# Rotary and differential attention in 32-row strips, with a second, transposed score matmul

### What is the reference?

```python
x = x + L0_attn_a(layernorm(x)); x = x + L0_ffn(layernorm(x))
x = x + L0_attn_b(layernorm(x)); x = x + L0_ffn(layernorm(x))     # attn_b: "differential"
x = x + L1_attn_a(layernorm(x)); x = x + L1_ffn(layernorm(x))
x = x + L1_attn_b(layernorm(x)); x = x + L1_ffn(layernorm(x))     # attn_b: "rope"

def L0_attn_b(x):       # 16 heads; two causal softmax maps per head, q and k of width 8, v of width 16
    q, k, v = x @ Wq + bq, x @ Wk + bk, x @ Wv + bv               # k and v: 8 heads, each used twice
    probs = softmax(causal(q * 8 ** -0.5 @ k.T))                  # [B, 16, 2, T, T]
    attn = (probs[:, :, 0] - lam * probs[:, :, 1]) @ v
    attn = attn * rsqrt(mean(attn * attn) + eps) * g_subln * (1 - LAMBDA_INIT)
    return attn @ Wo + bo

def L1_attn_b(x):       # 16 heads of width 16
    q, k, v = rope(x @ Wq.T), rope(x @ Wk.T), x @ Wv.T
    return softmax(causal(q @ k.T / 4)) @ v @ Wo.T
```

### Which lines change?

`build_strips` replaces `build_small_attention` for the differential and rope stages; splat keeps the old function. The 16 heads lie in groups of 4, one head per strip of 32 partitions. A unit is one group (and one of the two maps) of one batch; it has 12 lanes, three kinds by 4 heads. For each lane the scores are computed once with queries on the output rows, only for the row maximum, which VectorE takes after adding a mask held in SBUF and writes into q's rows as an extra feature. A second matmul, with keys on the output rows, computes the scores minus that maximum; small matmuls add the causal mask; ScalarE takes the exponential and writes it where the value matmul reads it. The row sum comes from a column of ones in v. In the differential stage each map is multiplied with the values by itself, and the two outputs are combined. A plan of slots, unrolled over all batches, sets the place of every projection, transpose and output. Score matmuls take float32.

```diff
+S_BANKS, E_BANKS, M_BANKS = (0, 1, 2), (3, 4, 5), (6, 7)
+LANES = 12
+QUERY_LANES = (((3, 0),), ((2, 0), (0, 3 * P)), ((1, 0),))
+KEY_LANES = (((0, 0),), ((1, 0), (3, 3 * P)), ((2, 0),))
+LANE_AT = (0, T, 2 * T)
+LANE_WIDTH = (T, T, T // 2)
+KEY_AT = (0, T, 2 * T, T + 3 * P)
+LIVE = 2 * T + T // 2
...
+    two = kind != "rope"
+    maps = 1 + two
+    QH = ins[f"{kind}_wq"].shape[-1]
+    KH = ins[f"{kind}_wk"].shape[-1]
+    VH = ins[f"{kind}_wv"].shape[-1]
+    kv_repeat = D // VH
+    dk = KH // H1
+    per_batch = NG * maps
+    units = B * per_batch
+    groups = B * NG
+    span = LANES * maps
+    lanes = units * LANES
+    E_LAG = span + 6
+    V_LAG = LANES + E_LAG + 2
+    ROWS_LAG = V_LAG + 2
+    RMS_LAG = ROWS_LAG + 5
+    OUT_LAG = ROWS_LAG + (8 if kind == "differential" else 2)
+    def batch_slot(b):
+        return b * per_batch * LANES
+    MOMENTS, NORMED, FIRST_T, PROJECT = (-44, -42, -38, -34) if not two else (-60, -57, -52, -48)
+    wide = lambda n: range(n * NT // 512)
+    plan = []
+    for b in range(B):
+        start = batch_slot(b)
+        plan += [(start + FIRST_T + k, "xT", b, k) for k in range(KD)]
+        at = start + PROJECT
+        for what, n in (("q", QH), ("k", KH), ("v", VH)):
+            for part in wide(n):
+                plan.append((at, what, b, part))
+                at += 2
+        for g in range(NG):
+            first = start + g * span
+            plan.append((first - 9, "q strip", b, g))
+            plan += [(first - 7 + 2 * i, f"k strip {i}", b, g) for i in range(maps)]
+            plan.append((first + span + 4, "q2 strip", b, g))
+        out = (per_batch * (b + 1) - 1) * LANES + OUT_LAG
+        for at in range(per_batch):
+            u = b * per_batch + at
+            plan += [(u * LANES + V_LAG, "values", b, at), (u * LANES + ROWS_LAG, "rows", b, at)]
+        plan += [(out + k, "oT", b, k) for k in range(KD)]
+        plan += [(out + 2 + half, "y", b, half) for half in range(2)]
+    plan.sort(key=lambda f: f[0])
+    number = {f[1:]: n for n, f in enumerate(plan)}
+    first_slot = batch_slot(0) + MOMENTS
+    last_slot = plan[-1][0]
...
+        def unit_of(lane):
+            u, at = divmod(lane, LANES)
+            return u, at // HG, at % HG
+        def group_of(u):
+            return u // per_batch, u % per_batch // maps, u % maps
...
+            def fill(what, b, part):
+                n = number[what, b, part]
+                bank = m_bank(n)
+                if n >= 2:
+                    wait_drained(pe, *plan[n - 2][1:])
+                if what == "xT":
+                    pe.wait_ge(norm.xn_ready.sem, norm.xn_ready.at(b, NT))
+                    last = to_columns(bank, lambda t: c.xn[:, t, part * P:(part + 1) * P])
+                elif what in ("q", "k", "v"):
+                    if (what, part) == ("q", 0):
+                        wait_drained(pe, "xT", b, KD - 1)
+                    last = project(bank, what, part)
+                elif what in ("q strip", "q2 strip"):
+                    if what == "q strip":
+                        wait_drained(pe, "q", b, wide(QH)[-1])
+                    else:
+                        after(pe, max_ready, (b * NG + part + 1) * span)
+                    tile = lambda t: q_rows[:, b % 2, t, part * HG:(part + 1) * HG, :].rearrange("p h d -> p (h d)")
+                    last = to_columns(bank, tile)
+                elif what.startswith("k strip"):
+                    wait_drained(pe, "k", b, wide(KH)[-1])
+                    shift = STEP - STEP * int(what[-1])
+                    at = shift + part * P
+                    last = to_columns(bank, lambda t: k_rows[:, b % 2, t, at:at + P])
+                elif what == "values":
+                    last = values(bank, b, part)
+                elif what == "rows":
+                    wait_drained(pe, "values", b, part)
+                    u = b * per_batch + part
+                    last = to_columns(bank, lambda t: ovT[:, u % 2, t * P:(t + 1) * P])
+                elif what == "oT":
+                    if kind == "differential":
+                        after(pe, group_done, (b + 1) * NG)
+                    else:
+                        wait_drained(pe, "rows", b, per_batch - 1)
+                    last = to_columns(bank, lambda t: attn[:, b % 2, t, part * P:(part + 1) * P])
+                else:
+                    if part == 0:
+                        wait_drained(pe, "oT", b, KD - 1)
+                    if "bo" in loads:
+                        nc.tensor.matmul(bank, c.ones[:, :], held["bo"][:, :], start=True, stop=True)
+                    for t in (2 * part, 2 * part + 1):
+                        for k in range(KD):
+                            last = nc.tensor.matmul(bank[:, (t % 2) * D:(t % 2 + 1) * D],
+                                                    attnT[:, k, t * P:(t + 1) * P], held["wo"][:, k, :],
+                                                    start=("bo" not in loads and k == 0), stop=(k == KD - 1),
+                                                    skip_group_check=True)
+                last.then_inc(m_filled.sem, 1)
+            def scores(lane):
+                u, lane_kind, j = unit_of(lane)
+                b, g, m = group_of(u)
+                if lane % span == 0:
+                    wait_drained(pe, f"k strip {maps - 1}", b, g)
+                if lane >= len(S_BANKS):
+                    after(pe, max_ready, lane - len(S_BANKS) + 1)
+                rows = slice(STRIP * j, STRIP * j + STEP * m + dk)
+                s = b * NG + g
+                for i, at in QUERY_LANES[lane_kind]:
+                    last = nc.tensor.matmul(c.bank[:, S_BANKS[lane % len(S_BANKS)], at:at + (i + 1) * P],
+                                            q_strip[rows, s % 2, i * P:(i + 1) * P], k_strip[m][rows, s % 3, 0:(i + 1) * P],
+                                            start=True, stop=True)
+                last.then_inc(s_filled.sem, 1)
+            def shifted_scores(lane):
+                u, lane_kind, j = unit_of(lane)
+                b, g, m = group_of(u)
+                if lane % span == 0:
+                    wait_drained(pe, "q2 strip", b, g)
+                if lane >= len(E_BANKS):
+                    after(pe, exp_done, lane - len(E_BANKS) + 1)
+                rows = slice(STRIP * j, STRIP * j + STEP * m + dk + 1)
+                s = b * NG + g
+                for i, at in KEY_LANES[lane_kind]:
+                    nc.tensor.matmul(c.bank[:, E_BANKS[lane % len(E_BANKS)], at:at + T - i * P],
+                                     k_strip[m][rows, s % 3, i * P:(i + 1) * P], q2_strip[rows, s % 2, i * P:T],
+                                     start=(at == 0), stop=False, skip_group_check=True)
+            def hide_future(lane):
+                u, lane_kind, j = unit_of(lane)
+                rows = slice(STRIP * j, STRIP * (j + 1))
+                for i, at in KEY_LANES[lane_kind]:
+                    for part in range(NT):
+                        first = at + part * STRIP
+                        last = nc.tensor.matmul(c.bank[:, E_BANKS[lane % len(E_BANKS)], first:first + STRIP],
+                                                future[rows, part, :], eye[rows, :],
+                                                start=False, stop=True, skip_group_check=True)
+                last.then_inc(e_filled.sem, 1)
+            def values(bank, b, part):
+                u = b * per_batch + part
+                g = part // maps
+                after(pe, exp_done, LANES * (u + 1))
+                for i in range(NT):
+                    for j in range(HG):
+                        last = nc.tensor.matmul(bank[STRIP * j:STRIP * (j + 1), i * P:T],
+                                                v_rows[:, b % 2, i, (g * HG + j) // kv_repeat, :],
+                                                pT[:, u % 2, j, KEY_AT[i]:KEY_AT[i] + T - i * P],
+                                                start=(i == 0), stop=(i == NT - 1))
+                return last
+            for slot in range(first_slot, last_slot + 1):
+                if 0 <= slot < lanes:
+                    scores(slot)
+                if 0 <= slot - E_LAG < lanes:
+                    shifted_scores(slot - E_LAG)
+                if 0 <= slot - E_LAG - 1 < lanes:
+                    hide_future(slot - E_LAG - 1)
+                for f in due(slot):
+                    fill(*f)
...
+            def exponentials(lane):
+                u, lane_kind, j = unit_of(lane)
+                after(act, e_filled, lane + 1)
+                if u >= 2 and lane % LANES == 0:
+                    after(act, m_filled, number[("values", *divmod(u - 2, per_batch))] + 1)
+                width = LANE_WIDTH[lane_kind]
+                nc.scalar.activation(pT[:, u % 2, j, LANE_AT[lane_kind]:LANE_AT[lane_kind] + width],
```

(334 more changed lines are left out.)

### Where does the old version spend its time?

How to read it: one execution, slowest core, us unless ns; L and a number is a source line. 1 busy time by engine, 2 the same in 40 slices (tenths; PEclk the granted TensorE clock), 3 DMA queues, 4 the chain that set the end, 5 groups by cost and what they waited for, 6 DMA issues and landing times. The chain is left out here.

```text
span 4140.9 us, 58182 instructions
## 1 busy us (share of the span) xinstructions
PE 3419.5 (83%) x17932; PEld 2077.1 (50%) x18036; DVE 2365.6 (57%) x5760; ACT 1637.8 (40%) x4696; POOL 666.1 (16%) x1752
## 2 busy tenths in 40 slices
PE   8999999976676776557777778899996777799998
PEld 5656565644443444244545545444444555444444
DVE  4444444554867868468779795333336666533333
ACT  2333333321856758028577583100005666210000
POOL 0000000010635437105143342000000000000000
PEclk9999999986977878569899998999998999999999
DMA  2111111100000000010000001122110000112211
GB/s 67 49 34 46 40 46 40 46 25 11 2 2 2 2 2 1 5 39 2 2 2 1 2 2 49 16 43 43 31 13 12 1 0 0 49 20 42 43 31 31
DMA packets 33275, 92.03 MB, mean 22 GB/s; under 512 B 4708, under 2 KB 9956, under 8 KB 30440
## 3 DMA queue, kind: packets, MB, share of 16 engines
q1 hardware_dynamic: 29928, 80.43, 8.2%
q0 software_dynamic: 3072, 8.39, 0.7%
HBM read 69.93 MB, written 2.10 MB: 17 GB/s over the span
## 5 line engine op out<-in xcount | busy, mean ns | idle before, releaser
L1829 ACT ACTIVATE moe_silu<-bank 128x512 f32<-128x512 f32 x64 | 38.3, 598 | 738.9 <-PE bank L1724 738.9
L1116 ACT ACTIVATE differential_probs<-bank,differential_neg_max 128x128 f32<-128x128 f32 (+3 forms) x512 | 269.6, 540 | 70.6 <-DVE differential_neg_max L1310 68.0
L1005 PE MATMUL bank<-causal,ident_bf 128*128 128x128 bf16 x1280 | 280.3, 229 | 19.0 <-ACT rope_probs L1116 5.6
L696 DVE COPY big_pT<-bank 128x128 f32<-128x128 f32 (+3 forms) x256 | 125.8, 491 | 290.0 <-PE bank L546 288.9
L1116 ACT ACTIVATE splat_probs<-bank,splat_neg_max 128x128 f32<-128x128 f32 (+3 forms) x512 | 270.8, 545 | 42.0 <-DVE splat_neg_max L1310 40.4
L639 ACT ACTIVATE big_probs<-bank,big_neg_max 128x128 f32<-128x128 f32 (+3 forms) x256 | 134.5, 528 | 336.2 <-DVE big_neg_max L683 336.2
L523 PE MATMUL bank<-x_normed_T,big_w 128*128 128x512 f32 x512 | 250.6, 614 | 0.0
L1310 DVE TENSOR_REDUCE differential_neg_max<-bank 128x1 f32<-128x128 f32 (+3 forms) x512 | 226.0, 483 | 37.4 <-PE bank L1005 35.6
L1310 DVE TENSOR_REDUCE splat_neg_max<-bank 128x1 f32<-128x128 f32 (+3 forms) x512 | 225.8, 482 | 35.7 <-PE bank L1005 35.2
L1717 PE MATMUL bank<-moe_xeT,moe_w 128*128 128x512 f32 x512 | 236.8, 605 | 0.0
L1014 PE MATMUL bank<-ident,differential_probs 128*128 128x128 f32 x640 | 144.3, 332 | 95.7 <-DVE differential_probs L1316 95.5
(11 more groups left out here) (354 smaller groups left out, 8039.9 us busy)
## 6 DMA issues: line engine op xcount, KB each, us to landing
big_w<-in_big_w SPq DMA_DIRECT2D x64, 449.0 KB, 3.2
moe_w<-in_moe_w SPq DMA_DIRECT2D x16, 1248.0 KB, 5.7
moe_rep<-moe_softT SPq DMA_DIRECT2D x128, 128.0 KB
big_wo<-in_big_wo POOLq DMA_DIRECT2D x64, 128.0 KB, 2.3
moe_sw<-in_moe_shared SPq DMA_DIRECT2D x2, 1088.0 KB, 5.8
x_resid<-in_x SPq DMA_DIRECT2D x1, 2048.0 KB, 8.4
out<-x_resid SPq DMA_DIRECT2D x1, 2048.0 KB, 7.5
splat_pT<-in_splat_pos SPq DMA_DIRECT2D x1, 1024.0 KB, 7.4
```

What stands on the lines that cost most here:

```text
L1005: nc.tensor.matmul(c.bank[:, bank, i * P:width], c.ident_bf[:, :], c.causal[:, :], start=False, stop=True).then_inc(s_filled[m].sem, 1)
L1116: nc.scalar.activation(probs[m][:, n % (LAG + 1), 0:width], c.bank[:, 2 * m + n % DEEP, 0:width], ACT.Exp, bias=neg_max[m][:, n:n + 1], ac ...
```

### How long did it take before?

| what | us |
|---|---|
| median of 3 runs | 4137.73 |
| the profiled execution's own time | 4142.54 |
| its span | 4140.9 |
| PE busy | 3419.5 (83%) |
| VectorE (DVE) busy | 2365.6 (57%) |
| ScalarE (ACT) busy | 1637.8 (40%) |
| GpSimd (POOL) busy | 666.1 (16%) |
| mean granted TensorE clock, share of full speed | 0.912 |

### What was expected?

TensorE, priced highest at 1.2 us per lane, 1.3 with stalls, sets the pace: 576 x 1.3 = 749 us plus about 55 for ends, 804 against 1129, 325 less; predicted 3810 us, range 3680 to 3970.

### Faster or slower?

Change in run time: +2.2%.

The kernel became slower: 4230.53 us, the median of 4 runs (4219.58 to 4236.46), against 4137.61 us in the same session. The ratio is 1.0225, with a 95% interval of 1.0205 to 1.0244. The forecast was 3810 us.

A forecast was written before the change was run, and what follows sets the result against it.

The forecast's parts named there:

- the risk: Differential and rope stages: row strips run one after the other, 4330 us in all; chance of slower 0.11.
- the price of TensorE: Both stages: scores, shifted scores and mask 0.6 to 0.7 us per lane plus full-width fills 0.5, together 1.2.
- 1.3 with stalls: Both stages: us taken per lane, with fills that stall the three-bank rings; 576 lanes give 749 us.
- Its strip part: Both stages, TensorE: scores, shifted scores and mask, about 0.6 to 0.7 us per lane if row strips overlap.
- Strips overlap: Both stages, TensorE: row strips overlap as column strips do, where four 512-column matmuls took 1.07 us together.
- The rival: Both stages: row strips in turn, 2.2 us per lane with mask and fills, 4330 us in all; chance of slower 0.11.
- The other engines: Both stages, per lane: VectorE 1.05 us for maxima, drains and finishing; ScalarE 0.85 us for exponentials and drains.
- 55 us: Both stages: time added for their first fills and last tails, about 55 us together.
- Full-width fills: Both stages, TensorE: full-width work among the strips, priced at 0.5 us per lane.

### Why was the prediction wrong?

The forecast was 325 us less; the kernel took 93 us more. The mechanism that it named as the risk (strips one after the other) didn't come true. The step that failed is the price of TensorE: 1.2 us for each of the 576 lanes (a lane is the two score matmuls of one head for up to 512 columns, with their mask and a share of the other matmuls), 1.3 with stalls. Its strip part was read from 10 us of the kernel before in which the granted clock was 1.00, and no term of the sum carries the clock. In the middle parts of the two stages 531 lanes took 1005 us, 1.89 us a lane, at a clock of 0.65 and 0.71. Times the clock that is 1.27 us, an estimate that takes all of it as TensorE's cycles: at the full clock the lane was priced nearly right.

- **The main cause: TensorE's clock.** The change puts most of TensorE's time into matmuls that feed 8 to 25 of the array's 128 rows. The granted clock fell from 0.80 to 0.65 in the differential stage and from 0.92 to 0.71 in the rope stage, with TensorE busy for 94% of both. With the same matmuls fed with zeros up to 32 rows, and not one column more or less, the clock was 0.79 and 0.92 and the kernel took 4035.8 us instead of 4230.5: 195 us, more than the whole loss, and faster than before the change (ratio 0.9762). With only the shifted of the two score matmuls on 32 rows it took 4154.2 us, at 0.70 and 0.79. This is shown. How rows, columns and overlap together set the clock stays open: one added matmul a lane that feeds all 128 rows left it at 0.63 and 0.71.
- **What the skill says of it.** The Trainium skill, in "TensorE: Matmul & The Clock Gate", Part 1, says that "the default state is throttled, and activity releases the throttle". If busy time is taken as activity, a TensorE that never rests would have run at full clock, which was the forecast's silent assumption. The trace differs: from 1355 to 1360 us TensorE was busy for 5.00 of 5 us at a clock of 0.50. The measurement decides; here it also depended on how many rows each matmul fed.
- **Strips overlap: right, but less than priced.** The forecast took over from column strips, where four matmuls of 512 columns took 1.07 us together, that row strips overlap as well, and set 0.6 to 0.7 us a lane for scores, shifted scores and mask. With 32 rows and at the full clock, the lanes of 512 columns come every 0.95 us where nothing of full width stands between them; in turn their four passes would be about 1.75 (an estimate from the 0.11 us per 128 columns of the transposes before). The average lane has 427 columns, so about 0.8 us if the time goes with the columns, also an estimate. The rival, 2.2 us a lane and 4330 us in all, had the strips in turn; the measured time came within 100 us of it, for another reason.
- **The other engines: right.** VectorE was priced at 1.05 us a lane and ScalarE at 0.85; they were busy for 0.90 and 0.70 (520 and 403 us over 576 lanes). That they would get far less to do is so, and it bought nothing, because TensorE had become the one that all waited for.
- **The rest of the miss, with the rows filled up to 32.** Both stages then took 1021 us where 804 was forecast. In their middle parts, 361 and 172 lanes took 540 and 280 us, 1.54 us a lane instead of 1.3: 127 us more. Most of that is again the clock, which was 0.83 and 0.98 in these parts; times the clock they would be about 448 and 274 us, 1.36 us a lane, an estimate that takes all of it as TensorE's cycles. In the differential part all 15 falls of the clock came right after waits of TensorE of about 0.6 us, nearly all for VectorE's maxima; no run took these waits away, so that they cause the falls isn't shown. The starts and ends took 201 us for the other 43 lanes, where 55 us and 43 x 1.3 were taken: 90 us more. At the start TensorE was busy for only 8.8 of the first 25 us and ran at 0.59.
- **Full-width fills among the strips were priced too low.** Projections, transposes, values and output kept TensorE busy, added up by their lines, for 402 us in the run with 32 rows (0.70 us a lane, 0.5 was forecast). Part of that is the clock: times the stages' clocks of 0.79 and 0.92 it is about 0.59, an estimate. Fills can cost overlap as well: one added full-height matmul per lane, about 0.33 us of work (an estimate from the 0.22 us that such a matmul took at the full clock before), cost 0.90 us, and with it each lane ran by itself. The Trainium skill, in "TensorEngine Tiling (Array Packing)", Key Properties, says that a change of tiling mode drains the engine; the run with that matmul agrees in kind, with 0.57 us a lane beyond the matmul's own work, but doesn't part a drain from other causes. How much of the 1.54 us a lane is lost overlap was not measured by itself and stays open.

### What carries over to other kernels?

Before pricing a rewrite for TensorE, look at what its new matmuls feed into the array: here matmuls of 8 to 25 rows held TensorE busy for 94% of the stage and still left it at half the clock for long stretches (0.65 and 0.71 in the mean), and every transpose and projection in the stage paid too. A price read at the full clock needs a term for the clock. Where the padding is there anyway, try contracting over the whole strip: the zeros cost no columns, and here they were worth 195 us. A full-height matmul in every lane cost 0.90 us, far more than its own work; whether a few of them together are cheaper than many apart was not run.

### What had not been expected of the hardware

- Rows of zeros raised the granted clock: from 0.65 to 0.79 and from 0.71 to 0.92, at the same columns. In the rope stage, 16 and 17 rows against 32 made the difference between 0.71 and 0.98 in its middle part (0.71 from 3225 to 3590 us in the kernel after).
- A full-height matmul of 512 columns in each lane didn't raise the clock (0.63 and 0.71 instead of 0.65 and 0.71), and cost 0.90 us a lane. With two of them it was 0.57 and 0.59.
- With 32 rows, the clock in the differential stage fell only after waits of TensorE of about 0.6 us (15 falls from 1060 to 1600 us); with 8 to 25 rows, 13 of 23 falls came with TensorE busy throughout.
- A float32 matmul of the strips leaves two records, and the second pass of one matmul doesn't start before the first is nearly done (1540.28 and 1540.81 us): a step that has no neighbours to run beside takes about 1.05 us at full clock, even where its two matmuls overlap.
